# The product with the output matrix moves from the scan to the route

### What does this kernel compute?

```python
# x: (4, 1024, 256), CH = 32, 64 heads of 8, state of 64, I = 512
y = Y.reshape(b, t, I)                    # chunked scan over the tokens, plus D * x
y = y * jax.nn.silu(gate)
y = y * jax.lax.rsqrt(jnp.mean(y * y, -1, keepdims=True) + EPS) * norm_weight
out = jnp.einsum('bti,hi->bth', y, out_proj_w)
return residual + out
...
x = x + _layernorm(mamba(_layernorm(x)))  # the first of these is "attn" in the kernel
x = x + _layernorm(experts(_layernorm(x)))  # top 6 of 64 experts, and a shared expert
```

### What was edited?

The scan no longer multiplies by the output matrix. It writes the gated y of each tile to a tensor in HBM (`y_scan`). ScalarE still squares y; GpSimd adds the four blocks of squares down to one, and TensorE sums that one block with a column of ones. The root, 1/rms, of each tile stays on the chip. The route loads y back, multiplies it by the output matrix (groups 0 to 2 ahead of its first transposes, 3 to 7 spread over the groups before), normalises the input again on ScalarE, and adds both on VectorE into `xm`. The scan's loads of x and its normalisation of x are gone; the route keeps three buffers of x in place of two.

```diff
 # scan, SyncE
-                    sp.wait_ge(s["xl"], done(n, 2))
-                    sp.dma_start(xin[:, q], x_tiles[:, bass.ds(n, 1), :].rearrange("p a b -> p (a b)")).then_inc(s[f"x_loaded{q}"], 16)
+                    sp.wait_ge(s["y_gated"], done(n))
+                    sp.dma_start(y_scan[bass.ds(n, 1)].rearrange("a p c -> (a p) c"), y[:, q]).then_inc(s[f"y_stored{q}"], 16)
 # scan, TensorE
-            def project_out(n, q):
...
+            def square_sums(n, q):
+                pe.wait_ge(s["y_sum"], done(n))
+                pe.wait_ge(s["ms_eps"], done(n, 1))
+                nc.tensor.matmul(pc[:, 0:1], ysum[:, q], c["ones"][:, 0:1], start=True, stop=True).then_inc(s["sq_done"], 1)
 
             def tile_round(n, q, ahead=2, behind=True):
                 if ahead > 0:
                     project_xbc(n + 1, 1)
                 decay_sums(n, q, (0, 1))
-                if behind:
-                    project_out(n - 1, 1 - q)
                 token_sums(n, q)
                 decay_sums(n, q, (2, 3))
                 within_chunks(n, q, (0, 1))
                 if ahead > 0:
                     project_gate(n + 1)
+                if behind:
+                    square_sums(n - 1, 1 - q)
                 within_chunks(n, q, (2, 3))
 # scan, ScalarE: layer_input is taken out
 # scan, GpSimd
+            def square_half_sums(n, q):
+                pool.wait_ge(s["y_sq"], done(n))
+                nc.gpsimd.tensor_tensor(half_sum[:], ysq[:, q, 0:2 * TILE], ysq[:, q, 2 * TILE:], ALU.add).then_inc(s["y_half"], 1)
+                pool.wait_ge(s["y_half"], done(n))
+                pool.wait_ge(s["sq_done"], done(n, 2))
+                nc.gpsimd.tensor_tensor(ysum[:, q], half_sum[:, 0:TILE], half_sum[:, TILE:], ALU.add).then_inc(s["y_sum"], 1)
...
                 for q in range(2):
                     n = 2 * it + q
+                    square_half_sums(n, q)
+                    stage(n + 2, q)
                     rms(n, q)
-                    stage(n + 2, q)
 # scan, VectorE: add_input is taken out, and mean_square moves from between the two
 # weigh() to behind silu_gate(); scale_off waits for y_stored in place of out_done
 # route, SyncE
+                for t in range(GT):
+                    if n:
+                        sp.wait_ge(s["out"], GT * (n - 1) + t + 1)
+                    sp.dma_start(yin[:, t], y_scan[n * GT + t]).then_inc(y_loaded[t], 16)
 # route, VectorE
+            def attention(n):
+                if n >= NG:
+                    return
+                dve.wait_ge(s["out"], GT * (n + 1))
+                dve.wait_ge(s["xl"], n + 1)
+                for t in range(GT):
+                    last = nc.vector.scalar_tensor_tensor(tok["xm"][:, n * GT + t, :], projected(n, t),
+                                                          tok["rms"][:, n * GT + t:n * GT + t + 1], tok["xm"][:, n * GT + t, :],
+                                                          ALU.mult, ALU.add)
+                last.then_inc(s["attn"], 1)
+                dve.wait_ge(s["attn"], n + 1)
 # route, ScalarE
+            def layer_input(n):
+                if n >= NG:
+                    return
+                act.wait_ge(x_loaded[n % X], 16 * (n // X + 1))
+                for t in range(GT):
+                    last = nc.scalar.activation(tok["xm"][:, n * GT + t, :], xin[:, n % X, t, :], ACT.Identity,
+                                                bias=tok["nbias"][:, n * GT + t:n * GT + t + 1],
+                                                scale=tok["rstd"][:, n * GT + t:n * GT + t + 1])
+                last.then_inc(s["xl"], 1)
 # route, TensorE
+            def project_out(n):
+                if n >= NG:
+                    return
+                if n == 3:
+                    pe.wait_ge(s["xm_turned"], 1)
+                if n == 4:
+                    pe.wait_ge(s["attn"], 4)
+                if n >= 5:
+                    pe.wait_ge(s["down_kept"], n - 4)
+                for t in range(GT):
+                    pe.wait_ge(y_loaded[t], 16 * (n + 1))
+                    for b in range(XB):
+                        last = nc.tensor.matmul(projected(n, t), yin[:, t, b * 128:(b + 1) * 128], c["w_out"][:, b, :],
+                                                start=(b == 0), stop=(b == XB - 1))
+                    last.then_inc(s["out"], 1)
...
+            for n in range(3):
+                project_out(n)
             transposes(0)
             logits(0)
-            for n in range(NG):
-                for b in range(SB):
-                    if n == 0 and b == 2:
-                        counts(n)
-                    gate_up(n, b)
+            project_out(3)
+            counts(0)
+            gate_up(0, 0)
+            gate_up(0, 1)
+            project_out(4)
+            gate_up(0, 2)
+            transposes(1)
+            logits(1)
+            down(0)
+            for n in range(1, NG):
+                gate_up(n, 0)
+                project_out(n + 4)
+                gate_up(n, 1)
+                gate_up(n, 2)
                 if n + 1 < NG:
                     transposes(n + 1)
                     logits(n + 1)
-                if n:
-                    counts(n)
+                counts(n)
                 down(n)
```

More of the change, by code:

```diff
@@ L371, in _, with scan @@
                     decay_sums(3)
-def scan(nc, c, res, kept, x_tiles, x_rows):
+def scan(nc, c, res, kept, y_scan, x_rows):
     names = ("proj_x0 proj_xbc proj_gate tap0 tap0_older0 tap0_older1 conv0 tap1 tap1_older0 tap1_older1 conv taps_halo conv_tanh xbc gate_tanh gate turned_x turned_bc moved_bc b_kept "
@@ L383, in scan @@
              "s0 s1 decayed0 state0 decayed1 state1 "
-             "y_scaled y_both y_gated y_sq out_done ms_eps rms xl attn x_loaded0 x_loaded1 filled pool_passed")
+             "y_scaled y_both y_gated y_sq y_half y_sum sq_done ms_eps rms y_stored0 y_stored1 filled pool_passed")
     blank_rows = x_rows.rearrange("(a p b) r -> a p (b r)", p=112, b=FILL // 112)
@@ L412, in scan @@
         skip_diag = kept["skip_diag"]
-        xin = sb("xin", [128, 2, H])
-        xl = sb("xl", [128, 2, H])
+        half_sum = sb("half_sum", [128, 2 * TILE])
+        ysum = sb("ysum", [128, 2, TILE])
         small = sb("small", [128, 2, 4])
-        pa, pb, pc, pd, pg, ph = (bank(f"bank_{k}") for k in ("xbc", "bc", "out", "x", "diag", "off"))
+        pa, pb, pc, pd, pg, ph = (bank(f"bank_{k}") for k in ("xbc", "bc", "squares", "x", "diag", "off"))
         ring = [bank("ring0"), bank("ring1")]
@@ L447, in _ @@
             sp.wait_ge(s["filled"], 16 * 4 * NT + LEAD)
+            for q in range(2):
+                sp.wait_ge(s[f"y_stored{q}"], 16 * (NT // 2) + LEAD)
         @block.tensor
@@ L595, in _ @@
                 tile_round(n, n % 2, ahead=min(2, NT - 1 - n))
-            project_out(NT - 1, 1)
+            square_sums(NT - 1, 1)
         @block.scalar
@@ L644, in token_exps @@
                 act.wait_ge(s["e_sum"], done(n))
-                act.wait_ge(s["out_done"], done(n, 2))
+                act.wait_ge(s["y_sum"], done(n, 2))
                 nc.scalar.activation(et[:, q], pd[:], ACT.Exp).then_inc(s["e_exp"], 1)
[L648 to L652, removed]
             def squares(n, q):
@@ L656, in squares, with tile_round @@
                 nc.scalar.activation(ysq[:, q], y[:, q], ACT.Square).then_inc(s["y_sq"], 1)
-            def tile_round(n, q, it, ahead=2):
+            def tile_round(n, q, ahead=2):
                 token_exps(n, q)
@@ L665, in tile_round @@
                     spread(n + 1, 1 - q)
-                layer_input(n, q, it)
                 if ahead > 1:
@@ L679, in _ @@
             chunk_exps(0, (0, 1))
-            tile_round(0, 0, 0)
+            tile_round(0, 0)
             with act.Fori(0, NT // 2 - 2) as it:
-                tile_round(2 * it + 1, 1, it)
-                tile_round(2 * it + 2, 0, it + 1)
+                tile_round(2 * it + 1, 1)
+                tile_round(2 * it + 2, 0)
             for n in range(NT - 3, NT):
-                tile_round(n, n % 2, n // 2, ahead=min(2, NT - 1 - n))
+                tile_round(n, n % 2, ahead=min(2, NT - 1 - n))
         @block.gpsimd
@@ L700, in stage @@
                 last.then_inc(s["masked_dA"], 1)
+            def square_half_sums(n, q):
[4 more added lines that the diff above has]
+                nc.gpsimd.tensor_tensor(ysum[:, q], half_sum[:, 0:TILE], half_sum[:, TILE:], ALU.add).then_inc(s["y_sum"], 1)
             def rms(n, q):
                 pool.wait_ge(s["ms_eps"], done(n))
-                nc.gpsimd.tensor_tensor(small[:, q, 1:2], small[:, q, 0:1], c["minus_half"][:, 0:1], ALU.pow)\
+                nc.gpsimd.tensor_tensor(res["rms"][:, bass.ds(n, 1)], small[:, q, 0:1], c["minus_half"][:, 0:1], ALU.pow)\
                     .then_inc(s["rms"], 1)
@@ L711, in _ @@
                     n = 2 * it + q
+                    square_half_sums(n, q)
+                    stage(n + 2, q)
```

(113 more changed lines are left out.)

### Where does the old version spend its time?

How to read it: one execution, slowest core, us unless ns; L and a number is a source line. 1 busy time by engine, 2 the same in 40 slices (tenths; PEclk the granted TensorE clock), 3 DMA queues, 4 the chain that set the end, 5 groups by cost and what they waited for, 6 DMA issues and landing times. The chain is left out here.

```text
span 1729.3 us, 42722 instructions
## 1 busy us (share of the span) xinstructions
PE 1444.2 (84%) x11754; PEld 1125.1 (65%) x11755; DVE 1172.8 (68%) x4493; ACT 784.8 (45%) x2166; POOL 655.5 (38%) x680
## 2 busy tenths in 40 slices
PE   4749999999999999994667683089999999999797
PEld 3637777777777777762344451078888888888686
DVE  3348998999899989974788874256666666666122
ACT  3537666666666666652322320034445554555011
POOL 5221223322222223311457776544444444444100
PEclk9979999999999999985888886589999999999899
DMA  4131332222223332211123222265656555565685
GB/s 136 48 98 59 114 116 101 97 97 97 97 97 114 115 110 97 97 50 49 65 101 115 102 110 104 81 189 179 182 179 188 178 181 178 180 182 152 214 296 202
DMA packets 103878, 222.55 MB, mean 129 GB/s; under 512 B 18707, under 2 KB 62357, under 8 KB 103829
## 3 DMA queue, kind: packets, MB, share of 16 engines
q1 hardware_dynamic: 47056, 127.15, 23.0%
q0 software_dynamic: 20352, 57.37, 8.8%
q10 hardware_dynamic: 36420, 37.44, 8.1%
HBM read 97.51 MB, written 124.39 MB: 128 GB/s over the span
## 5 line engine op out<-in xcount | busy, mean ns | idle before, releaser
L1530 POOL DMA_INDIRECT y_rows<-p_y,p_to x228 | 218.6, 959 | 262.0 <-ACT p_y L1689 173.9
L1580 PE MATMUL p_y<-p_w,p_hT 88*128 x912 | 234.8, 379 | 0.0
L1324 POOL DMA_INDIRECT x_rows<-row,scatter_to x192 | 189.6, 987 | 100.1 <-issue 56.5
L1663 ACT ACTIVATE p_th<-p_h 128x176 f32<-128x176 f32 x230 | 72.9, 317 | 300.0 <-DVE p_picked L1617 199.4
L704 POOL TENSOR_TENSOR small<-small,c_minus_half 128x1 f32<-128x1 f32 x32 | 17.6, 550 | 494.6 <-DVE small L823 494.6
L1562 PE MATMUL p_h<-p_w,p_xT 128*128 x920 | 191.0, 330 | 11.3 <-issue 4.7
L640 ACT ACTIVATE xbd<-xdt 32x128 f32<-32x128 f32 x512 | 157.1, 307 | 68.5 <-DVE xdt L770 62.9
L1633 DVE SCALAR_TENSOR_TENSOR p_h<-p_th,p_h 128x176 f32<-128x176 f32 x230 | 77.6, 338 | 135.8 <-ACT p_th L1663 135.6
L1580 PEld LDWEIGHTS p_y<-p_w,p_hT 88*128 88x128 f32 x912 | 154.9, 190 | 12.4
L1562 PEld LDWEIGHTS p_h<-p_w,p_xT 128*128 128x128 f32 x920 | 138.2, 190 | 37.9 <-issue 32.4
L724 DVE SCALAR_TENSOR_TENSOR acc<-xw,c_conv_w,acc 128x128 f32<-128x128 f32 x480 | 146.8, 356 | 22.4 <-ACT acc L609 17.9
(11 more groups left out here) (252 smaller groups left out, 3029.0 us busy)
## 6 DMA issues: line engine op xcount, KB each, us to landing
x_rows<-fill SPq DMA_DIRECT2D x128, 479.5 KB, 5.2
p_xe<-x_rows ACTq DMA_DIRECT2D x234, 137.0 KB
p_y<-y_rows SPq DMA_DIRECT2D x32, 768.0 KB, 5.5
p_w<-in_w SPq DMA_DIRECT2D x128, 176.0 KB
p_x<-in_x SPq DMA_DIRECT2D x16, 512.0 KB, 3.8
xin<-in_x SPq DMA_DIRECT2D x32, 128.0 KB, 2.1
out<-p_res ACTq DMA_DIRECT2D x8, 512.0 KB, 3.2
y_rows<-p_y,p_to POOLq DMA_INDIRECT x228
```

Of the source, the lines that this page charges most:

```text
L1324: nc.gpsimd.indirect_dma_start(tok["x_rows"], bass.IndirectOffsetOnAxis(ap=tok["scatter_to"][:, r, t, k:k + 1], axis=0), tok["row"][:, r, ...
L1530: pool.indirect_dma_start(y_rows, bass.IndirectOffsetOnAxis(ap=to[:, q], axis=0), ys[:, q], None)\
L1580: last = nc.tensor.matmul(ps_y[q % 2][:, 0:H], hT[:, q % 2, k * TILE:(k + 1) * TILE], w2[:, bass.ds(buffer, 1), k * H:(k + 1) * H].rearran ...
```

### How fast was the old version?

| what | value |
|---|---|
| time, median of 3 runs | 1730.94 us (1728.68 to 1733.36) |
| profiled execution: its time, its span | 1731.17 us, 1729.3 us |
| busy over the span: PE, DVE, ACT, POOL | 84%, 68%, 45%, 38% |
| busy from 400 to 500 us (scan): PE, DVE, ACT, POOL | 95.15, 89.94, 62.78, 28.84 us, granted clock 1.00 |
| busy from 980 to 1020 us (route): PE, DVE, ACT, POOL | 30.03, 32.83, 12.57, 30.96 us of 40, granted clock 0.87 |
| one round of the scan, between two exponentials of line 646 | 401.45 to 421.78 us, 20.33 us |
| last `add_input` of the scan (L830) | at 789.85 us |
| slots of a group of the route ready (L1089), first and last of 8 | 838.6 and 1059.0 us |

### Faster or slower?

Slower: a run takes 2.0% more time than it did.

The changed kernel takes 1766.20 us (median of 4 runs, 1765.07 to 1767.81) against 1731.77 us of the kernel before (now also of 4 runs): a ratio of 1.0202, with a 95% interval of 1.0184 to 1.0219. It is slower, outside the range given, and on the other side of the forecast.

What follows compares the result with a forecast made beforehand. In the scan TensorE's queue was taken as almost without a pause, VectorE right behind. 1731 us less 57 (54 scan, 3 drain) plus 30 for the route gave 1704 us, range 1674 to 1732 us.

Steps and rivals of the forecast that it cites:

- TensorE's queue loses 1.89 us (the output product) and 1.05 us (the one-column sums) a round and gets 0.26 us back: In the scan, TensorE sheds the output product and eight one-column matmuls, 1.89 and 1.05 us, and regains two, about 0.26 us.
- The staging moves earlier and frees the copies; about 1.4 us may go: In the scan, GpSimd's 4.70 us staging block moves off VectorE's copies of B and C, saving about 1.4 us.
- Both engines land near 18.6 us a round: In the scan, TensorE and VectorE both reach about 18.6 us a round, from a tile's round of 20.33 us.
- The 54 us that I booked: Scan gain: 1.75 us for each of 31 rounds, 54 us.
- The route: After the scan, work returns: start 20 us later, and five further groups with 2 us of additions each cost 10 us.
- The gain that I gave to the drain, 3 us: At the drain after the last tile, 3 us were to be saved.
- The strongest way to the other side: Scan bound by VectorE and TensorE round trips gains about 20 us, route loses 35 or more: 1745 us; slower 0.13.

### Why was the prediction wrong?

The main cause of the slower time: the change moves GpSimd's staging (a copy and four multiplications, about 5 us a round) forward onto VectorE's older convolution taps and slows them from 347 to 586 ns each, 3.6 us a round. The slowed taps then hold up the round, also where TensorE has its full clock (20.17 us, against 20.42 us before), and what the scan had won on TensorE is lost; the work that went to the route is paid there in full. With the staging alone held until VectorE has ended its copies of B and C (parts of the convolution's result), and all else of the change left as it is, a round falls from 20.42 to 17.79 us and the kernel from 1766.20 to 1683.51 us, 0.9700 of the kernel before (0.9677 to 0.9723).

- **"TensorE's queue loses 1.89 us (the output product) and 1.05 us (the one-column sums) a round and gets 0.26 us back": right.** TensorE's busy time fell from 95.15 to 85.27 us of 100, although part of what is left ran at a lower clock, and it waits 1.96 us for VectorE in the middle of each round. Between the two kernels with the staging out of the way, both at full clock, it fell by 2.6 us a round (98.64% of 19.52 us and 93.69% of 17.79 us).

- **"The staging moves earlier and frees the copies; about 1.4 us may go": the step that failed.** The copies were freed, even more than forecast (2.3 us a round). But I asked only what the staging would leave, not what it would land on: the taps pay 3.6 us. So VectorE, which was to lose 1.9 us a round with the addition, got 0.35 us more (18.74 us busy a round, 18.39 us before). The timeline had the answer in it. In the kernel before, the slowed instructions were those that ran during the staging and have no operand in the accumulation memory: the copies (935 and 689 ns against 191 and 287 ns) and the product of the tanh (1038 against 814 ns). The taps read both their tensors from the on-chip memory too. The weighing and the gate, which read the accumulation memory, stay at 683 to 689 and at 676 to 677 ns wherever the staging lies.

  The Trainium skill, "SBUF — State Buffer", section "Who interferes with whom", states the rule (SBUF is the on-chip memory): a VectorE instruction with two SBUF inputs contends with a GpSimd instruction that reads SBUF, one with at most one SBUF input, outside the two-port modes, does not, and the pair of ports that the two engines share is an exclusive lock. The traces agree for the taps and for the instructions that read the accumulation memory: nine taps of one round took between 337 and 1131 ns, beside GpSimd multiplications of 1.09 us. The copies have one such input; in which mode they ran no run here shows.

- **"Both engines land near 18.6 us a round": it was 20.42 us**, against 20.49 us before. The 54 us that I booked were 2.2 us. With the staging held behind the copies in both kernels the change takes a round from 19.52 to 17.79 us, 1.73 us, where I had 1.75 us; that this is so near is partly luck. This pair starts from a kernel that is already 0.97 us a round faster, and the terms of the forecast add up to another number: 20.33 us less 2.68 us, plus 0.6 us of waiting, is 18.25 us for TensorE, and 20.33 us less 1.88 us is 18.45 us for VectorE; the step from there to 18.6 us was not worked out.

- **Why the same move does no harm in the kernel before.** With the staging moved forward there and nothing else, the taps went to 577 ns and the time stayed (0.9999, interval 0.9987 to 1.0012): TensorE's queue, 95 us of 100, was about as long as VectorE's slowed one, 93 us. Two engines stood near the limit, and the change relieved one and loaded the other.

- **The clock is a smaller part.** TensorE's granted clock fell from 1.00 to a mean of 0.95 in the scan: behind its wait of 1.96 us the same 64 matmuls take 1.16 us that take 0.76 us elsewhere in the round. Four products that nobody reads, put into its pause, brought it to 1.00 and the kernel to 1753.58 us, 12.6 us less than the changed kernel; the taps stayed at 582 ns and the round at 20.13 us.

- **The route: right in size.** I put its start 20 us later and the rest at 10 us. From the scan's last exponential to the first slots it is 21.8 us longer, over the seven further groups 10.7 us. I had priced four of the twelve products that stand ahead of the first transposes; that did no harm, because the other eight ran while the first group was normalised. Whether it is VectorE's additions, 1.66 us a group, that cost the 10.7 us was not tried. The gain that I gave to the drain, 3 us, didn't come: the last root was taken at 786.52 us where the last addition stood at 789.85 us before, but the route's first instructions on VectorE came at 798.81 us against 796.62 us. What holds that passage was not tried; the last store of y, issued at 783.78 us ahead of four stores of 479.5 KB, is one candidate.

- **The strongest way to the other side was named by its outcome, not by its cause.** It had the scan bound by VectorE's round trips with a gain of 0.6 us a round, and 1745 us; slower by over 0.3% got a chance of 0.13. Its 35 us for the route came close: from the last exponential to the end it was 35.7 us. VectorE did hold up the scan, through slowed instructions and not through round trips.

With the staging out of the way in both, the change is worth 18 us in the medians (1701.61 to 1683.51 us). The two profiled executions are 21.1 us apart: 53.5 us won over the 31 rounds, 1.0 us ahead of them, and 33.4 us paid from the last exponential on.

### What carries over to other kernels?

When a change moves work of GpSimd in time, lay its new stretch over VectorE's timeline and look at each instruction there: those with both operands in the on-chip memory, and plain copies, got 1.3 to five times as long here where they met GpSimd, and those that read the accumulation memory did not change. Put GpSimd's long blocks beside the latter, by a wait on a semaphore that VectorE already signals; one such line took the changed kernel from 1766.20 to 1683.51 us and the kernel before from 1731.80 to 1701.61 us. And when two engines are both busy for about 90% of the time or more, sum the other again with everything that the change moves onto it before you book what relieving the one will win: here 54 us were booked and 2.2 us came.

### What did the runs show of the hardware that was not expected?

- Both sides of the clash paid, and not alike. While VectorE stood idle, just before the first round of the kernel before, three of GpSimd's multiplications took 1034 to 1036 ns; they took 1090 ns in the mean beside the taps and 1204 ns where the staging met the copies. The taps went from 347 to 586 ns, the larger of the copies from 287 to 689 ns and the smaller from 191 to 935 ns.
- Two places for the same work that load VectorE about alike can differ through TensorE's clock. With the staging behind the taps VectorE was busy for 18.1 to 18.9 us of a round, with the staging on the taps for 18.7 us, yet the round was 22.95 us instead of 20.42: TensorE waited in several short pauses (0.70 and 1.34 us in one round) and was granted 0.79 of its clock, with matmuls at half their speed (1.99 against 1.11 us for the same eight). In its three rounds that were granted 0.92 a round took 20.73 or 20.74 us, about the 20.8 us of the changed kernel's rounds at 0.92.
- Idle matmuls in a pause of 2.0 us made the kernel faster, by 12.6 us, though they add 1.9 us of work to each round.
